# Expert blocks of two independently assigned 128-row halves in a two-layer gated transformer kernel

### Which function is being tuned?

```python
x = x + tanh(g_xattn[0]) * xattn0(layernorm(x), ctx, mask)      # 16 heads, 64 keys
x = x + tanh(g_ffn[0])   * ffn0(layernorm(x))
x = x + tanh(g_xattn[1]) * xattn1(layernorm(x), ctx, ...)
x = x + tanh(g_ffn[1])   * ffn1(layernorm(x))                   # expert choice, gelu

def ffn0(h):                                                    # W1 [8,128,512], W2 [8,512,128]
    logits = h @ Wg.T
    scores, idx = top_k(logits, 2); scores = softmax(scores)
    act = silu(einsum('nd,edf->enf', h, W1))
    out = einsum('enf,efd->ned', act, W2)
    return sum(scores[:, :, None] * take_along_axis(out, idx[:, :, None], 1), axis=1)
```

### Which lines change?

A block still has 256 rows, but its two halves of 128 may belong to different experts, and each expert's rows are rounded up to 128. That makes 20 blocks a group. The down weights of all eight experts (2 MB) are loaded once, at the start, into the tile that had held the f16 keys (layer 1's weights are loaded there later, as before); the down products find them by a register that TensorE reads from the expert table, two reads a block. The up weights are loaded for each half, so each block still loads 512 KB. The up products become eight of 128 rows. The f16 keys move to a ring of six batches, and GpSimd's keys of batch c wait for the score products of batch c - 6.

```diff
-SW = 256
-NBS = tuple(2 * n * P // SW + E - 1 for n in GT)
-NB = max(NBS)
+SW = 128
+BW = 2 * SW
+NBS = tuple(-(-(2 * n * P // SW + E - 1) // 2) for n in GT)
+NB = 2 * max(NBS)
+KEPT = 6
...
-        expert = sb("expert", [1, NALL], U32)
+        expert = sb("expert", [1, 2 * NALL], U32)
+        k16 = sb("k16", [P, KEPT, 2 * QUADS, S], F16)
...
-        k16 = w_down1[:, :, :, :].rearrange("p e k d -> p (e k d)").bitcast(F16).rearrange("p (b h s) -> p b h s", b=B, h=2 * QUADS)
...
+            load(sp, "ld_w0", w_down1[:, :, :, :].rearrange("p e k d -> p e (k d)"), a["w0"][:, :, F:2 * F].rearrange("e p f -> p e f"))
...
-                e = sp.value_load(expert[0:1, bass.ds(n, 1)], min_val=0, max_val=E - 1)
+                e = [sp.value_load(expert[0:1, bass.ds(2 * n + t, 1)], min_val=0, max_val=E - 1) for t in range(2)]
                 if store_g is not None:
                     sp.wait_ge(s["b_y"], n - DEEP + 1)
-                sp.dma_start(wb[:, r, :], a["w0"][bass.ds(e, 1), :, :].squeeze(0)).then_inc(got_w[r], 16)
+                for t in range(2):
+                    sp.dma_start(wb[:, r, t * F:(t + 1) * F], a["w0"][bass.ds(e[t], 1), :, 0:F].squeeze(0)).then_inc(got_w[r], 16)
...
             def keys(c):
                 if c % BG == 0:
                     pool.wait_ge(s["keys_in"], c // BG + 1)
-                pool.tensor_tensor(k16[:, c, :, :], k0m[:, c, :].unsqueeze(1).broadcast_to([P, 2 * QUADS, S]),
+                if c >= KEPT:
+                    pool.wait_ge(s["a_s"], TPB * (c - KEPT + 1))
+                pool.tensor_tensor(k16[:, c % KEPT, :, :], k0m[:, c, :].unsqueeze(1).broadcast_to([P, 2 * QUADS, S]),
...
-                    ins = mm(bank[r], q16[rows, c % 2, t * P:(t + 1) * P], k16[rows, c, :, :], start=True, stop=True)
+                    ins = mm(bank[r], q16[rows, c % 2, t * P:(t + 1) * P], k16[rows, c % KEPT, :, :], start=True, stop=True)
...
+            def experts_of(n):
+
+                return [pe.value_load(expert[0:1, bass.ds(2 * n + t, 1)], min_val=0, max_val=E - 1) for t in range(2)]
+
...
-                pe.wait_ge(got_w[r], nth(n, r))
+                pe.wait_ge(got_w[r], 2 * nth(n, r))
...
                 for f in range(FC):
-                    ins = mm(big[u][:, f * SW:(f + 1) * SW], wb[:, r, f * P:(f + 1) * P], xt[:, u, :], start=True, stop=True)
+                    for t in range(2):
+                        ins = mm(big[u][:, f * BW + t * SW:f * BW + (t + 1) * SW],
+                                 wb[:, r, t * F + f * P:t * F + (f + 1) * P], xt[:, u, t * SW:(t + 1) * SW],
+                                 start=True, stop=True)
...
             def b_down(n, u, r, first=False):
 
+                e = experts_of(n)
                 pe.wait_ge(s["b_act"], n + 1)
...
-                for t in range(SW // P):
+                for t in range(2):
                     for f in range(FC):
-                        ins = mm(bank[2 + u][:, t * D:(t + 1) * D], hid0[:, u, f, t * P:(t + 1) * P], wb[:, r, F + f * D:F + (f + 1) * D],
-                                 start=(f == 0), stop=(f == FC - 1))
+                        ins = mm(bank[2 + u][:, t * D:(t + 1) * D], hid0[:, u, f, t * P:(t + 1) * P],
+                                 w_down1[:, bass.ds(e[t], 1), f, :].squeeze(1), start=(f == 0), stop=(f == FC - 1))
```

More of the change, by code:

```diff
@@ L241, in build @@
         hid = area_h[:, :].rearrange("p (u f n) -> p u f n", u=2, f=FC)
-        hid0 = area_h[:, 0:2 * FC * SW].rearrange("p (u f n) -> p u f n", u=2, f=FC)
+        hid0 = area_h[:, 0:2 * FC * BW].rearrange("p (u f n) -> p u f n", u=2, f=FC)
         zt2 = [area_w[:, o:o + 2 * CW].rearrange("p (u n) -> p u n", u=2) for o in (0, 6656)]
@@ L268, in build @@
         logits1 = [bank[2], bank[1]]
-        names = """ld_ctx ld_kv ld_const ld_keys ld_q ld_v ld_rest ld_c ld_mask ld_e1 ld_r stored
+        names = """ld_ctx ld_kv ld_const ld_keys ld_q ld_v ld_rest ld_c ld_mask ld_w0 ld_e1 ld_r stored
             pe_k pe_v pe_c consts keys_in vals_in c_in ln1_in bias_in act_in pool_setup masks_ready
@@ L295, in nth @@
             return 16 // DEEP * (n - r) + 16
-        slots_in = [nc.dram_tensor(f"slots_in{g}", (NBS[g] * SW, D), F32, kind="Internal").ap() for g in range(GR)]
-        slots_out = [nc.dram_tensor(f"slots_out{g}", (NBS[g] * SW, D), F32, kind="Internal").ap() for g in range(GR)]
+        slots_in = [nc.dram_tensor(f"slots_in{g}", (NBS[g] * BW, D), F32, kind="Internal").ap() for g in range(GR)]
+        slots_out = [nc.dram_tensor(f"slots_out{g}", (NBS[g] * BW, D), F32, kind="Internal").ap() for g in range(GR)]
         def block_rows(tables, g, n):
-            rows = tables[g].rearrange("(n t p) d -> p n t d", p=P, t=SW // P)
+            rows = tables[g].rearrange("(n t p) d -> p n t d", p=P, t=BW // P)
             return rows[:, bass.ds(n - NB0[g], 1), :, :].squeeze(1)
         LOADS = {"ld_ctx": 1, "ld_kv": 2, "ld_const": 2, "ld_keys": 2, "ld_q": 5, "ld_v": 1, "ld_rest": 5, "ld_c": 4,
-                 "ld_mask": 2, "ld_e1": 2, "ld_r": 1}
+                 "ld_mask": 2, "ld_w0": 1, "ld_e1": 2, "ld_r": 1}
         def loaded(eng, which):
@@ L366, in _ @@
                 sp.dma_start(rows.rearrange("(p r) d -> p r d", p=P),
-                             zero_e[:, 0:D].unsqueeze(1).broadcast_to([P, NBS[g] * SW // P, D])).then_inc(s["xs_clear"], 16)
+                             zero_e[:, 0:D].unsqueeze(1).broadcast_to([P, NBS[g] * BW // P, D])).then_inc(s["xs_clear"], 16)
             sp.wait_ge(s["b_pos"], 1)
             def block_load(g, n, r, store_g=None):
-                e = sp.value_load(expert[0:1, bass.ds(n, 1)], min_val=0, max_val=E - 1)
+                e = [sp.value_load(expert[0:1, bass.ds(2 * n + t, 1)], min_val=0, max_val=E - 1) for t in range(2)]
                 if store_g is not None:
                     sp.wait_ge(s["b_y"], n - DEEP + 1)
-                sp.dma_start(wb[:, r, :], a["w0"][bass.ds(e, 1), :, :].squeeze(0)).then_inc(got_w[r], 16)
+                for t in range(2):
+                    sp.dma_start(wb[:, r, t * F:(t + 1) * F], a["w0"][bass.ds(e[t], 1), :, 0:F].squeeze(0)).then_inc(got_w[r], 16)
                 sp.dma_start(x_row[:, r, :, :], block_rows(slots_in, g, n)).then_inc(got_x[r], 16)
@@ L607, in b_xt @@
                 act.wait_ge(s["b_tx"], n + 1)
-                act.activation(xt[:, u, :], bank[0][:, 0:SW], ACT.Copy).then_inc(s["b_xt"], 1)
+                act.activation(xt[:, u, :], bank[0][:, 0:BW], ACT.Copy).then_inc(s["b_xt"], 1)
             def b_hidden(n, u):
@@ L985, in b_tx @@
                 pe.wait_ge(got_x[r], nth(n, r))
-                for t in range(SW // P):
+                for t in range(BW // P):
                     ins = pe.transpose(bank[0][:, t * P:(t + 1) * P], x_row[:, r, t, :], ident[:, :])
                 ins.then_inc(s["b_tx"], 1)
+            def experts_of(n):
+                return [pe.value_load(expert[0:1, bass.ds(2 * n + t, 1)], min_val=0, max_val=E - 1) for t in range(2)]
             def b_up(n, u, r, first=False):
                 pe.wait_ge(s["b_xt"], n + 1)
-                pe.wait_ge(got_w[r], nth(n, r))
+                pe.wait_ge(got_w[r], 2 * nth(n, r))
                 if not first:
@@ L1021, in _ @@
             pe.wait_ge(s["a_mt"], B)
+            loaded(pe, "ld_w0")
             b_tx(0, 0)
@@ L1495, in route_group @@
                     ch.done(dve.reduce_sum(posf[:, k, tiles], scr[:, nt * k:nt * (k + 1), :], AX.X))
-                nb = NBS[g]
+                nb = 2 * NBS[g]
                 ch.link(dve.tensor_tensor(starts[:, 0:nb, :], cnt[0:1, 2, :].unsqueeze(1).broadcast_to([1, nb, E]),
@@ L1500, in route_group @@
                 ch.link(dve.reduce_sum(expertf[:, 0:nb], starts[:, 0:nb, :], AX.X))
-                ch.link(dve.tensor_scalar(expert[:, NB0[g]:NB0[g] + nb], expertf[:, 0:nb], float(E - 1), None, ALU.min))
+                ch.link(dve.tensor_scalar(expert[:, 2 * NB0[g]:2 * NB0[g] + nb], expertf[:, 0:nb], float(E - 1), None, ALU.min))
                 dve.tensor_copy(pos[:, :, tiles], posf[:, :, tiles]).then_inc(s["b_pos"], 1)
@@ L1514, in y_out @@
                     dve.wait_ge(kept[r], nth(n - DEEP, r))
-                dve.tensor_copy(y_row[:, r, :, :], bank[2 + r % 2][:, 0:SW].rearrange("p (t d) -> p t d", d=D))\
+                dve.tensor_copy(y_row[:, r, :, :], bank[2 + r % 2][:, 0:BW].rearrange("p (t d) -> p t d", d=D))\
                     .then_inc(s["b_yr"], 1)
```

### Where does the old version spend its time?

One profiled execution on the slowest core, in us unless ns is written; L12 is line 12 of the kernel. 1 busy time (PEld: TensorE's weight loads), 2 busy tenths in 40 slices (PEclk: granted clock), 3 DMA queues, 4 the chain that ended last, 5 costly groups with the idle time before them and its releaser, 6 DMA issues.

```text
span 664.8 us, 10475 instructions
## 1 busy us (share of the span) xinstructions
PE 532.5 (80%) x3644; PEld 383.4 (58%) x3644; DVE 391.8 (59%) x1100; ACT 237.5 (36%) x424; POOL 231.5 (35%) x279
## 2 busy tenths in 40 slices
PE   4068885658879999989999972435997988999997
PEld 3025443525448999979998962322464534455576
DVE  5937886578845664424776358588245397122366
ACT  0035553125513333333333442114663436423311
POOL 2599986037704037704764057500000003000000
PEclk9569997559969999989999995558999899999999
DMA  7950000001153578858886371100000000000011
GB/s 209 296 173 1 2 1 1 0 17 52 54 166 118 169 222 261 255 171 239 256 268 194 115 301 52 40 0 1 0 1 0 2 0 0 9 9 16 17 32 48
DMA packets 60811, 62.63 MB, mean 94 GB/s; under 512 B 6243, under 2 KB 52323, under 8 KB 60515
## 3 DMA queue, kind: packets, MB, share of 16 engines
q1 hardware_dynamic: 56674, 53.71, 26.5%
q0 software_dynamic: 4096, 8.40, 4.1%
HBM read 43.74 MB, written 18.35 MB: 93 GB/s over the span
## 4 chain that ended last, share of the span: by engine, by line
PE 61%; DVE 22%; POOL 5%; issue 5%; ACT 3%; DMA 3%; SPq 1%; DVEq 0%; POOLq 0%; ACTq 0%
PE bank L1007 8%; PE big L997 7%; PE bank L1183 7%; PE big L1168 7%; PE low L1204 5%; POOL slots_in L461 4%; PE big L843 3%; PE bank L862 3%; PE bank L866 2%; PE low L819 2%; PE low L1155 2%; PE low L791 2%; PE bank L873 2%; DVE x L1533 1%; PE bank L804 1%
## 5 line engine op out<-in xcount | busy, mean ns | idle before, releaser
L1428 DVE SCALAR_TENSOR_TENSOR area_h<-area_h,big 128x1024 f32<-128x1024 f32 x46 | 56.1, 1220 | 67.3 <-ACT area_h L612 66.5
L1007 PE MATMUL bank<-area_w,area_h 128*128 128x128 f32 x736 | 90.6, 277 | 0.8 <-DVE area_h L1428 0.8
L997 PE MATMUL big<-area_w 128*128 128x256 f32 x368 | 90.0, 389 | 1.2 <-ACT area_w L608 1.2
L461 POOL DMA_INDIRECT slots_in<-area_z,pos x64 | 61.6, 962 | 77.6 <-DVE pos L1502 58.7
L612 ACT ACTIVATE area_h<-big 128x1024 f32<-128x1024 f32 x46 | 47.1, 1024 | 114.3 <-PE big L997 114.3
L1007 PEld LDWEIGHTS bank<-area_w,area_h 128*128 128x128 f32 x736 | 86.5, 193 | 1.0 <-DVE area_h L1428 1.0
L997 PEld LDWEIGHTS big<-area_w 128*128 128x128 f32 x368 | 68.3, 196 | 9.6 <-ACT area_w L608 1.8
L1183 PE MATMUL bank<-area_h,w_down 128*128 128x512 f32 x128 | 60.6, 609 | 0.0
L710 ACT ACTIVATE area_h<-big 128x512 f32<-128x512 f32 x64 | 38.0, 597 | 57.3 <-PE big L1168 57.1
L478 POOL TENSOR_SCALAR z<-x,rstd,shift 128x128 f32<-128x128 f32 x16 | 8.1, 516 | 125.8 <-DVEq L1697 87.4
L1380 DVE TENSOR_REDUCE neg_max<-low 128x16 bf16<-128x1024 f32 x32 | 39.1, 1221 | 14.4 <-PE low L819 14.4
(11 more groups left out here) (246 smaller groups left out, 970.5 us busy)
## 6 DMA issues: line engine op xcount, KB each, us to landing
area_w<-in_w SPq DMA_DIRECT2D x46, 512.0 KB, 3.8
slots_in<-zero_e SPq DMA_DIRECT2D x2, 2944.0 KB, 15.2
area_w<-slots_in SPq DMA_DIRECT2D x46, 128.0 KB, 3.8
slots_out<-area_w SPq DMA_DIRECT2D x46, 128.0 KB, 3.7
x<-in_x SPq DMA_DIRECT2D x8, 256.0 KB, 5.0
w_up<-in_w_up SPq DMA_DIRECT2D x1, 2048.0 KB, 7.9
w_down<-in_w_down SPq DMA_DIRECT2D x1, 2048.0 KB, 13.1
out<-x SPq DMA_DIRECT2D x16, 128.0 KB, 1.8
```

What stands on the lines that cost most here:

```text
L461: pool.indirect_dma_start(out=slots_in[g], out_offset=bass.IndirectOffsetOnAxis(ap=pos[:, k, t:t + 1], axis=0), in_=z_all[:, t, :], in_off ...
L997: ins = mm(big[u][:, f * SW:(f + 1) * SW], wb[:, r, f * P:(f + 1) * P], xt[:, u, :], start=True, stop=True)
L1007: ins = mm(bank[2 + u][:, t * D:(t + 1) * D], hid0[:, u, f, t * P:(t + 1) * P], wb[:, r, F + f * D:F + (f + 1) * D], start=(f == 0), stop= ...
L1428: dve.scalar_tensor_tensor(hid0[:, u, :, :], hid0[:, u, :, :], 1.0, big[u][:, :].rearrange("p (f n) -> p f n", f=FC), ALU.add, ALU.mult).t ...
```

### How fast was the old version?

| | us |
|---|---|
| median of 3 runs | 664.36 (662.85 to 664.5) |
| the profiled execution, own time | 666.63 |
| the profiled execution, span | 664.8 |
| TensorE busy | 532.5 (80%) |
| VectorE busy | 391.8 (59%) |
| ScalarE busy | 237.5 (36%) |
| GpSimd busy | 231.5 (35%) |

### What happened to the run time?

Change in run time: +2.6%.

| | us |
|---|---|
| before, median of 4 runs | 664.43 (662.85 to 664.65) |
| after, median of 4 runs | 681.81 (677.71 to 682.69) |
| ratio after to before | 1.0255, 95% interval 1.0209 to 1.03 |
| profiled execution after, own time and span | 681.01 and 679.2 |

The change is slower by 17.4 us. In the two profiled executions, whose spans differ by 14.4 us, the same five events show where the time goes; each is read from a row of its timeline.

A forecast was written before the change was run, and what follows sets the result against it. The prediction took TensorE as full in the block stage, at 3.74 us a block. Its sum was 664.4 - 11.2 (saved blocks) + 5.9 (key ring) + 13 (register reads) + 1 (narrower up products) = 673 us, range 658 to 694.

The forecast's parts named there:

- Group 0's three saved blocks buy nothing: Between the groups: group 1 cannot start before GpSimd's last scatter, at 281.75 us, so TensorE would only wait longer; gain nothing.
- Keys of batch 11 wait, the mask work behind them moves, batch 9's rows come late, 5.9 us lost: Attention: mask work moves from 59.98 to about 73.4 us, rows ready at 93.5, wanted at 87.58; about 5.9 us lost.
- 13 us for register reads not hidden: Blocks: two TensorE register reads each, 0.45 us not hidden, over nine blocks before the second routing and twenty behind the scatter.
- Three blocks of group 1 give 11.2 us, less 1 for narrower products, and no new DMA limit: Group 1: three blocks saved at 3.74 us; narrower up products may add about 1 us; 512 KB a block stays.

### Why the prediction had the direction and range, and undersized the loss

The main cause of the 17.4 us is two new costs on TensorE, together larger than what the regrouped blocks gain. Reading the expert registers and forming the addresses on TensorE's own queue cost 12.6 us: with fixed addresses and no reads (the choice of the down weights left out) the kernel took 669.25 us in place of 681.81. The ring of six key tiles, for which first GpSimd and then TensorE wait, cost 8.2 us alone and 9.6 us where the reads were gone too (673.65 for 681.81; 659.67 for 669.25): eight tiles in place of six remove that wait. With both removed, the regrouped blocks took 659.67 us against 664.70 for the kernel before, ratio 0.9918 (0.9886 to 0.995): a gain of 5.0 us. So 12.6 + 9.6 - 5.0 make the loss.

The forecast was 673 us, 8.6 us slower, with 658 to 694 as its range; 681.8 lies within it, but the loss is twice the forecast. Step by step (group 0 and group 1 are the first and the second half of the tokens):

- **Group 0's three saved blocks buy nothing: right.** Group 1 waits for GpSimd's last scatter. The wait of TensorE for group 1's first rows grew from 1.90 to 8.44 us.
- **Keys of batch 11 wait, the mask work behind them moves, batch 9's rows come late, 5.9 us lost: the wait right, what follows it put at nothing.** The wait cost 6.0 us: TensorE stood 6.97, of which 0.93 is there in every step. What the forecast left out is the clock: 1.00 in that place before, and 0.59 on average in the 8 us behind the wait, its lower level in part (1.2 of 2.4 GHz). The Trainium skill, page "TensorE: Matmul & The Clock Gate", section "What's actually happening", gives an idle array the lower level; the trace agrees, with 0.59 behind the wait. From batch 9's transposes to the last reciprocal of the attention it took 14.6 us in place of 11.8; with eight tiles it took 11.8 again. So the ring's term was 8.8 us in the trace, between the 8.2 and 9.6 us of the runs. The last reciprocal came 9.7 us late; the other 0.9 was there before batch 9 and is not the ring's.
- **13 us for register reads not hidden: the size near the measured 12.6 (14.0 with eight key tiles), the price by luck.** It was made of 0.45 us on 29 blocks, guessed from a gap of 0.74 us on the DMA queue, which another engine fills. In group 1 the guess fits: its 20 blocks took 97.2 us, with fixed addresses 88.3, which is 0.44 us a block. On the nine blocks ahead of the second routing it gives 4: TensorE stood 3.7 us for "issue" from 186 to 252 us, and not at all with fixed addresses. The first scatter of group 1 came 1.7 us later than with them, and with eight tiles 5.1 us later (245.74 for 240.66). A row for a read itself was in the trace before: SyncE's own read of the table, median 274 ns, near the 302 ns that TensorE's took.
- **Three blocks of group 1 give 11.2 us, less 1 for narrower products, and no new DMA limit: too much.** With both costs removed group 1 took 87.9 us in place of 95.0, so it gave 7.1 us, not 10.2, and the kernel gained 5.0 in all. With fixed addresses and six tiles a block took 4.04 us on average, though an undisturbed one took 3.79: TensorE waited four times, 2.3 us in all, for block rows. Bytes per block were indeed the same; the loads were late all the same. Whether the fourth transfer, the second read on SyncE or the shorter rows make them late was not tried. Group 1 also starts at a lower clock: 0.50 in its first 6 us, before 0.72, and its first 16 down products took 3.78 us, before 2.72; with both costs removed they still took 3.62. The length of the wait ahead does not explain it alone: with fixed addresses, behind 12.2 us in place of 8.44, the clock was 0.72.
- **Not in the forecast:** the part behind the blocks, whose code is the same, took 283.5 us in place of 281.0. The runs with one or both costs removed had 282.5 to 284.3 there, so neither cost makes it. In the trace it goes with the clock. In stretches of 30 us from the last block results on, the granted clock was 0.83 before and 0.77 after in the third, 0.94 and 0.89 in the fifth, and rows that came 11.9 us late at the start come 13.1 late behind the third and 14.4 behind the fifth. Why the clock is lower there stays open. With both costs removed, the attention still ended 1.6 us late (last reciprocal at 101.01 us, before 99.37), and the time from group 0's first scatter to group 1's was 3.6 us shorter than before (95.7 for 99.3); neither was isolated.

The errors add up: the gain fell short by 5.2 us (5.0 for 10.2), the ring cost 3.7 more than its 5.9, the reads 0.4 less than their 13. That makes 8.5 of the 8.8 us between 673 and 681.8.

### What carries over to other kernels?

A register that TensorE read for its own addresses was work on its own queue here, 1.5 us a block: on an engine that is full, price each read and address step from the queue's rows in the trace, and expect the part that queued work does not cover to show as "issue". A buffer made smaller delays whatever stands behind its refill in program order: follow the waiting engine's stream to the next thing that another engine needs, and count the low clock after the wait as well. A saving counts only in the stage whose end it moves; here half of the removed blocks stood in front of a scatter.

### What did the runs show of the hardware that was not expected?

- A register read from on-chip memory took 302 ns (median) on TensorE's queue and 274 to 278 ns on SyncE's. The Trainium skill, page "DMA: Bandwidth & Descriptors", section "Latency and other measured facts", lists a floor of about 600 ns for a tensor_load; here the reads took half of that, and the measurement decides.
- Of the 1.5 us a block that reads and addresses take on TensorE's queue, about 0.4 us lengthened a block of group 1 (4.46 us, with fixed addresses and no reads 4.04). The other 1.1 us lengthened nothing; that they passed under matmuls already queued, or within waits for rows, is likely, but no run separates the two.
